# Weight splits, decay resets, a gate and GpSimd's share of the products in a three-phase decoder layer

## The chip, the cores and the metric

The kernel runs on one core of one Trainium2 chip. The metric is the device time of one execution in microseconds (us), taken as the median of several runs. The kernel before has a median of 4578.73 us over 3 runs (4569.02 to 4586.21).

## What is computed

One decoder layer on x of 16 rows (the batch) x 256 positions x 512 channels, in three steps, each followed by a residual sum and a layernorm:

```python
def _mamba(x, W_in, conv_w, conv_b, W_xproj, W_dt, b_dt, A_log, Dp, W_out):
    xc, z = jnp.split(x @ W_in, 2, axis=-1)              # 1024 channels each
    xc = _silu(conv(xc, conv_w) + conv_b)                # 4 taps along the positions
    x_dbl = xc @ W_xproj                                 # 1 + 16 + 16 columns
    delta = jax.nn.softplus(x_dbl[..., :1] @ W_dt + b_dt)
    Bp, Cp = x_dbl[..., 1:17], x_dbl[..., 17:]
    A = -jnp.exp(A_log)
    def step(h, inp):                                    # 1024 channels x 16 states
        d_t, B_t, C_t, x_t = inp
        h = jnp.exp(d_t[..., None] * A) * h + d_t[..., None] * B_t[:, None, :] * x_t[..., None]
        return h, jnp.einsum('bds,bs->bd', h, C_t)
    y = scan(step, 0, ...) + xc * Dp
    return (y * _silu(z)) @ W_out

x = _layernorm(x + _mamba(x, ...))
x = _layernorm(x + cross_attention(x, ctx, mask))        # 16 heads of 32
x = _layernorm(x + product_key_experts(x) + dense_ffn(x))
```

## The kernel before

Three phases run one after the other: `mamba_phase`, `cross_phase`, `expert_phase`. Each is written as five instruction streams, one per engine (TensorE is `nc.tensor`, ScalarE `nc.scalar`, VectorE `nc.vector`, GpSimd `nc.gpsimd`, SyncE issues the DMAs). An engine runs its stream strictly in order and waits at `wait_ge(semaphore, value)`; so the order of work is what is written by hand, and a wait holds back everything behind it on its engine.

**The mamba phase** runs `step(b, p)` for 16 rows b. A row is cut into 32 *units* (`UNITS`): unit n covers 128 of the 1024 channels (m = n // 4) and 4 of the 16 states, so its tiles are 128 x 1024 (4 states x 256 positions). For each unit:

- ScalarE makes the decay, four exponentials into one of two PSUM tiles (`decays`, L437, `NDECAY` = 2). It stands two units ahead, and needs the tile of the unit before the last to be free.
- GpSimd makes the input tile, u times B (`inputs`, L621), into one of eight slots of `h`. The tile u = delta x xc (`make_u`, L641) serves eight units; a row has four of them, the first two made in the row before (after input tiles 26 and 31), the others after input tiles 7 and 15.
- VectorE scans (`scan`, L545), 1024 elements per partition.
- Either VectorE multiplies the scanned tile by C right behind the scan (L552, written into the slot of `h`; the scan then went in place in PSUM), or GpSimd does (`product`, L630), three units behind its input tiles. `on_pool(unit)` says which. In what follows "product n" is that of unit n and "scan n" its scan.
- TensorE sums the four states into `y_acc` (`reduce`, L328), four units behind its own loop.

Between units VectorE does other work at fixed places of the row. A *reset* (L508) writes a large number into the first position of two channel blocks of delta, so that the decay of position 0 is zero; it waits for the u made of the same blocks, and ScalarE's decays of every eighth unit wait for it. A *gate* (L514) multiplies a finished `y_acc` by silu(z); TensorE's next sum into that tile waits for it. `low_x` (L556) makes the low half of x for the row after the next, `convolve` (L497) its convolution.

All big matrices are multiplied in two fp16 halves: ScalarE makes the high half of a weight or an activation, VectorE the low half from the fp32 value and the high one, and TensorE does three products. At a phase's start this *split* is done once for each weight, by the loads as they land: in the mamba phase w_in in four pieces (L444 high, L566 low), in the cross phase w_k, w_v, w_q, w_o, in the expert phase w_query (L1637 high, L1868 low). SyncE queues the loads of the first phase in this order: x of row 0, the four pieces of w_in, seven small tensors, w_out, x of row 1. `w_loaded` counts those behind w_in (8 loads) there, and masks and biases (5 loads) in the cross phase.

Ahead of the first row the streams wait and begin like this:

```python
# TensorE                          # ScalarE
pe.wait_ge(w_loaded, 16 * 8)       act.wait_ge(w_loaded, 16 * 8)
pe.wait_ge(w_lo, KD)               a_neg = exp(a_neg)              # L371
pe.wait_ge(set_up, N_SET_UP)       high_x(0, 0); w_in high x4; high_x(1, 1)
pe.wait_ge(y_skip, MI)
# VectorE: a_neg, conv_w, 8 x skip, low_x of rows 0 and 1, then w_in low x4
```

In the cross phase TensorE waits for five loads and all four splits ahead of its first product, and ScalarE and VectorE wait for the five loads ahead of everything. In the expert phase ScalarE's first instruction is the high half of w_query.

Of the kernel before, what the change touches and what calls it, by code (L numbers as in the profile page):

```python
# [18 lines left out]
MI = DI // P  # L19
# [25 lines left out]
def mamba_phase(nc, sems, args):  # L45
# [6 lines left out]
    with ExitStack() as ctx:  # L52
# [66 lines left out]
        def on_pool(unit):  # L119
            return unit % 8 in (1, 4, 6)  # L120
# [161 lines left out]
        def _(pe):  # L282
            pe.wait_ge(w_loaded, 16 * 8)
            pe.wait_ge(w_lo, KD)
            pe.wait_ge(set_up, N_SET_UP)
            pe.wait_ge(y_skip, MI)
# [47 lines left out]
            for kind, b, i, bank in first_groups:  # L334
                if bank in filled:
                    pe.wait_ge(*filled[bank])
                filled[bank] = emptied(kind, b, i)
                make(kind, b, b % 2, i, front[bank])
# [30 lines left out]
        def _(act):  # L369
            act.wait_ge(w_loaded, 16 * 8)  # L370
            nc.scalar.activation(a_neg[:], a_neg[:], ACT.Exp).then_inc(a_ready, 1)  # L371
            act.wait_ge(a_ready, 2)
            act.wait_ge(set_up, N_SET_UP)

# [67 lines left out]
            for c in range(KD):  # L442
                act.wait_ge(win_loaded[c], 16)
                nc.scalar.activation(w_in[:, 0, c], w_stage(c), ACT.Copy, scale=W_SCALE).then_inc(w_hi, 1)  # L444
            high_x(1, 1)
            for kind, b, i, bank in first_groups:
# [6 lines left out]

            for unit in range(2):
                decays(0, 0, unit)
# [27 lines left out]
        def _(dve):  # L483
            dve.wait_ge(a_ready, 1)
            nc.vector.tensor_scalar(a_neg[:], a_neg[:], -1.0, -1.0e-27, ALU.mult, ALU.min).then_inc(a_ready, 1)
            dve.wait_ge(w_loaded, 16 * 8)
            nc.vector.tensor_scalar(conv_w[:], conv_w[:], UNSCALE, None, ALU.mult).then_inc(conv_step, 1)
            dve.wait_ge(conv_step, 1)
            dve.wait_ge(set_up, N_SET_UP)

# [68 lines left out]

            for m in range(MI):  # L560
                nc.vector.tensor_scalar(skip[:, m, :], ident[:], d_skip[:, m:m + 1], None, ALU.mult).then_inc(y_skip, 1)
            low_x(0, 0)
            low_x(1, 1)
            for c in range(KD):
                dve.wait_ge(w_hi, c + 1)
                nc.vector.scalar_tensor_tensor(out=w_in[:, 1, c], in0=w_stage(c), scalar=W_SCALE, in1=w_in[:, 0, c],  # L566
                                               op0=ALU.mult, op1=ALU.subtract).then_inc(w_lo, 1)
            for i in range(4):
# [6 lines left out]
            def step(b, p):  # L575
                for unit in range(UNITS):
# [6 lines left out]
                    if unit in (15, 20, 30):  # L583
                        gate(b, p, {15: 0, 20: 1, 30: 2}[unit])
# [6 lines left out]
                    if unit in (26, 30) and ahead(b, 1):  # L591
                        reset(b + 1, 1 - p, (unit - 26) // 4)
# [1481 lines left out]
```

## Time and profile before

| | us |
|---|---|
| median of 3 runs (4569.02 to 4586.21) | 4578.73 |
| profiled execution | 4568.72 |
| its span on the core | 4566.9 |

Busy time by phase, from the windows of the profile:

| window (us) | PE | DVE | ACT | POOL |
|---|---|---|---|---|
| mamba, 0 to 2003 | 1726.77 | 1812.29 | 1260.99 | 1809.78 |
| cross, 2003 to 2799 | 709.47 | 563.48 | 429.57 | 290.37 |
| experts, 2799 to 4566 | 1657.16 | 1540.80 | 685.29 | 1149.32 |

PE is TensorE, DVE VectorE, ACT ScalarE, POOL GpSimd. A busy time is the sum of the durations of the engine's instructions in the window; the rest of the window the engine was idle, most often at a wait. Which wait ended last is told in the profile by what is put in brackets behind an instruction: the idle time ahead of it and the instruction that released it. Times in the views are us from the start of the span.

### The profile page before, as it was taken

What the parts mean: (1) busy time and instruction counts of PE and PEld (TensorE: products, weight loads), DVE (VectorE), ACT (ScalarE), POOL (GpSimd) and SP (SyncE); (2) the same over time, 40 slices, a digit from 0 to 9 for tenths busy, and PEclk for the clock granted to TensorE, in tenths of its full rate; (3) what the DMA queues carried; (4) which work ended last, traced back from release to release, by engine and by line L of the source; (5) the groups of instructions that cost most, each with busy time, mean ns of one, the idle gap of its engine ahead of it and who ended that gap; (6) DMA issues with size and microseconds to landing.
All of it is one profiled execution on the core that took longest, in us unless ns stands there. A gap on an engine that the chain in (4) does not pass through costs nothing. (4 is left out here: it accounts for less than half of the span.)

```text
span 4566.9 us, 71571 instructions
## 1 busy us (share of the span) xinstructions
PE 4093.4 (90%) x24960; PEld 2777.1 (61%) x24960; DVE 3916.6 (86%) x5620; ACT 2375.8 (52%) x4702; POOL 3249.5 (71%) x1560
## 2 busy tenths in 40 slices
PE   4898889999889888859999995999999999999998
PEld 3666667666666666636666663555555555555554
DVE  4999999999999999947777776889898989898996
ACT  4666666666666666626555553334343434343443
POOL 2999999999999999933334343666666666666665
PEclk8999999999999999979999997999999999999999
DMA  3111111111111111122222224223222322232222
GB/s 109 47 49 41 50 44 49 43 47 50 52 43 51 52 52 47 47 79 84 75 103 83 106 77 155 93 88 102 89 97 89 98 91 97 89 100 93 97 90 73
DMA packets 96642, 344.46 MB, mean 75 GB/s; under 512 B 10051, under 2 KB 10819, under 8 KB 95045
## 3 DMA queue, kind: packets, MB, share of 16 engines
q1 hardware_dynamic: 96324, 340.16, 21.7%
q8 instruction: 208, 3.41, 0.3%
q14 instruction: 110, 0.89, 0.1%
HBM read 297.66 MB, written 42.47 MB: 74 GB/s over the span
## 5 line engine op out<-in xcount | busy, mean ns | idle before, releaser
L621 POOL TENSOR_TENSOR h<-u,b_all 128x1024 f32<-128x1024 f32 x512 | 1195.7, 2359 | 12.5 <-PE y_acc L328 12.5
L437 ACT ACTIVATE decay<-delta,a_neg 128x256 f32<-128x256 f32 x2048 | 853.2, 463 | 651.1 <-DVE h L552 522.2
L328 PE MATMUL y_acc<-h,ident 128*128 128x256 f32 x4096 | 989.3, 393 | 127.1 <-POOL h L630 86.5
L328 PEld LDWEIGHTS y_acc<-h,ident 128*128 128x128 f32 x4096 | 786.4, 196 | 291.6 <-POOL h L630 100.6
L545 DVE TENSOR_TENSOR_SCAN decay<-decay,h 128x1024 f32<-128x1024 f32 x320 | 730.9, 2284 | 26.1 <-ACT decay L437 26.1
L1952 POOL TENSOR_TENSOR act_w<-act_w 128x1024 f32<-128x1024 f32 x128 | 315.6, 2466 | 500.4 <-ACT act_w L1625 500.4
L1189 POOL TENSOR_TENSOR e<-e,inv 128x1024 f32<-128x1024 f32 x128 | 242.3, 1893 | 488.2 <-DVE inv L1069 488.2
L630 POOL TENSOR_TENSOR h<-h,c_all 128x1024 f32<-128x1024 f32 x192 | 464.9, 2421 | 80.6 <-DVE h L545 80.6
L40 PE MATMUL front<-x_t,w_in 128*128 128x256 f16 x3072 | 382.3, 285 | 108.6 <-DVE conv L497 63.2
L1942 POOL TENSOR_TENSOR ex<-exp_xy 128x2048 f32<-128x2048 f32 x128 | 466.5, 3644 | 1.2 <-issue 1.2
L545 DVE TENSOR_TENSOR_SCAN h<-decay,h 128x1024 f32<-128x1024 f32 x192 | 438.2, 2282 | 31.7 <-ACT decay L437 30.8
L1788 DVE SCALAR_TENSOR_TENSOR act_w<-reach_ps,ex 128x512 f32<-128x512 f32 x512 | 328.7, 683 | 144.4 <-PE reach_ps L1520 122.5
L40 PEld LDWEIGHTS front<-x_t,w_in 128*128 128x128 f16 x3072 | 310.8, 102 | 183.4 <-DVE conv L497 74.7
L552 DVE TENSOR_TENSOR h<-decay,c_all 128x1024 f32<-128x1024 f32 x320 | 391.8, 1224 | 14.4
L1625 ACT ACTIVATE act_w<-act_w 128x2048 f32<-128x2048 f32 x128 | 244.7, 1912 | 278.8 <-DVE act_w L1806 278.7
L40 PE MATMUL out_ps<-w_ffn,hid_parts 128*128 128x512 f16 x1536 | 356.9, 383 | 0.0
L40 PE MATMUL up_ps<-f_x_t,w_ffn 128*128 128x256 f16 x3072 | 356.3, 272 | 0.0
L40 PE MATMUL out_ps<-up_e,w_exp 128*128 128x512 f16 x1536 | 352.5, 379 | 3.4 <-DVE w_exp L1861 3.4
L1006 ACT ACTIVATE e<-score_ps,shift,scale_b 128x256 f32<-128x256 f32 x512 | 283.7, 564 | 137.1 <-DVE shift L1064 137.1
L40 PE MATMUL dot_ps<-down_t,f_x_t 128*128 128x512 f16 x1536 | 352.5, 379 | 0.0
L1613 ACT ACTIVATE w_exp<-f_turn_ps 128x512 f16<-128x512 f32 x128 | 76.1, 595 | 494.5 <-PE f_turn_ps L1506 494.5
L40 PEld LDWEIGHTS up_ps<-f_x_t,w_ffn 128*128 128x128 f16 x3072 | 298.5, 98 | 55.6
(190 smaller groups left out, 6904.5 us busy)
## 6 DMA issues: line engine op xcount, KB each, us to landing
w_ffn<-w_late_parts SPq DMA_DIRECT2D x128, 1024.0 KB, 5.0
b_all<-bc SPq DMA_DIRECT2D x64, 512.0 KB, 3.8
c_all<-bc SPq DMA_DIRECT2D x64, 512.0 KB, 4.6
piece<-in_w_late SPq DMA_DIRECT2D x32, 512.0 KB, 4.4
w_late_parts<-piece_parts SPq DMA_DIRECT2D x32, 512.0 KB, 3.0
x_stage<-in_x_t SPq DMA_DIRECT2D x16, 512.0 KB, 5.6
x_tok<-in_x_tok SPq DMA_DIRECT2D x16, 512.0 KB, 3.4
x<-x_tok SPq DMA_DIRECT2D x16, 512.0 KB, 2.7
```

The lines of the kernel that those rows point to most:

```text
L40: mm = nc.tensor.matmul(out, lhs(a, c), rhs(b, c), start=(start and c == 0 and n == 0), stop=(stop and c == chunks - 1 and n == 2), skip_g ...
L328: mm = nc.tensor.matmul(y_acc[m // 2 % 2][:, m % 2, :], ident[:], h[:, h_slot(p, unit), s, :], start=False, stop=(unit % 8 == 7 and s == H ...
L437: last = nc.scalar.activation(decay[unit % NDECAY][:, s, :], delta[:, p, m, :], ACT.Exp, scale=a_neg[:, m, s0 + s:s0 + s + 1])
L545: nc.vector.tensor_tensor_scan(flat_h if on_pool(unit) else flat, flat, flat_h, 0.0, ALU.mult, ALU.add).then_inc(scan_done, 1)
L552: nc.vector.tensor_tensor(hu, a[:], c_all[:, s0:s0 + HS, :], ALU.mult).then_inc(hc_ready, 1)
L621: nc.gpsimd.tensor_tensor(h[:, h_slot(p, unit)], ub, b_all[:, s0:s0 + HS, :], ALU.mult).then_inc(bu_ready, 1)
L630: nc.gpsimd.tensor_tensor(hu, hu, c_all[:, s0:s0 + HS, :], ALU.mult).then_inc(ph_ready, 1)
L1006: ins = nc.scalar.activation(e[:, u % 4, n, :], score_ps[u % 2][:, n, :], ACT.Exp, bias=shift[:, p, u, n:n + 1], scale=scale_b[:, p, 0, qt ...
L1625: nc.scalar.activation(act_w[:, i % 2], act_w[:, i % 2], ACT.Silu).then_inc(silu_ready, 1)
L1788: ins = nc.vector.scalar_tensor_tensor(out=act_w[:, i % 2, hh].rearrange("p x y -> p (x y)"), in0=reach_ps[k][:], scalar=TOP + 0.5, in1=ex ...
L1942: nc.gpsimd.tensor_tensor(ex[:, i % 2], exp_xy[:, t, :, q * QX:(q + 1) * QX].unsqueeze(3).to_broadcast([P, PH, QX, NK]), exp_xy[:, t, :, X ...
L1952: nc.gpsimd.tensor_tensor(w[:, 0:2], w[:, 0:2], w[:, 2:4], ALU.add).then_inc(half_ready, 1)
```

## The change

In the mamba phase GpSimd multiplies units 1, 5 and 7 of each eight instead of 1, 4 and 6 (12 of 32 in both). The gate of the row's first `y_acc` stands ahead of scan 13 instead of scan 15. The two resets for the next row stand ahead of scans 28 and 31 instead of 26 and 30.

At the start of the mamba phase, ScalarE and VectorE split w_in ahead of the wait for the other loads; a_neg, conv_w and skip are made behind that, and TensorE waits for them at its first x_dbl product, not ahead of the first w_in product. In the cross phase each kind of product waits for its own split only, and ScalarE and VectorE wait for masks and biases behind the splits. In the expert phase the high half of w_query stands behind the first emptied tile of turned x on ScalarE, and its low half between the two low halves of x on VectorE.

```diff
         def on_pool(unit):
-            return unit % 8 in (1, 4, 6)
+            return unit % 8 in (1, 5, 7)
...
         @block.tensor
-            pe.wait_ge(w_loaded, 16 * 8)
             pe.wait_ge(w_lo, KD)
-            pe.wait_ge(set_up, N_SET_UP)
-            pe.wait_ge(y_skip, MI)
...
+                if kind == "xdbl":
+                    pe.wait_ge(w_loaded, 16 * 8)
+                    pe.wait_ge(set_up, N_SET_UP)
+                    pe.wait_ge(y_skip, MI)
                 make(kind, b, b % 2, i, front[bank])
...
         @block.scalar
-            act.wait_ge(w_loaded, 16 * 8)
-            nc.scalar.activation(a_neg[:], a_neg[:], ACT.Exp).then_inc(a_ready, 1)
-            act.wait_ge(a_ready, 2)
-            act.wait_ge(set_up, N_SET_UP)
...
                 nc.scalar.activation(w_in[:, 0, c], w_stage(c), ACT.Copy, scale=W_SCALE).then_inc(w_hi, 1)
+            act.wait_ge(w_loaded, 16 * 8)
+            nc.scalar.activation(a_neg[:], a_neg[:], ACT.Exp).then_inc(a_ready, 1)
             high_x(1, 1)
+            act.wait_ge(conv_step, 1)
...
+            act.wait_ge(a_ready, 2)
             for unit in range(2):
                 decays(0, 0, unit)
...
-                    if unit in (15, 20, 30):
-                        gate(b, p, {15: 0, 20: 1, 30: 2}[unit])
+                    if unit in (13, 20, 30):
+                        gate(b, p, {13: 0, 20: 1, 30: 2}[unit])
...
-                    if unit in (26, 30) and ahead(b, 1):
-                        reset(b + 1, 1 - p, (unit - 26) // 4)
+                    if unit in (28, 31) and ahead(b, 1):
+                        reset(b + 1, 1 - p, (unit - 28) // 3)
```

The cross phase, TensorE:

```diff
-            pe.wait_ge(w_loaded, 16 * 5)
-            pe.wait_ge(split_lo, len(weights))
-            pe.wait_ge(set_up, 3)
...
+                if is_zero(b):
+                    pe.wait_ge(*{"xt": (set_up, 3), "k": (split_lo, 1), "v": (split_lo, 2), "q": (split_lo, 3),
+                                 "o": (split_lo, 4)}[kind])
```

The expert phase, ScalarE and VectorE:

```diff
-            act.wait_ge(w_staged, 16)
-            nc.scalar.activation(w_query[:, 0].rearrange("p c n -> p (c n)"), ex[:, 0].rearrange("p h x y -> p (h x y)"),
-                                 ACT.Copy, scale=W_SCALE).then_inc(stage_hi, 1)
...
+                if (kind, i) == ("xt", 0):
+                    act.wait_ge(w_staged, 16)
+                    nc.scalar.activation(w_query[:, 0].rearrange("p c n -> p (c n)"),
...
-            for i in range(TT):
-                low_x(0, 0, i)
+            low_x(0, 0, 0)
             dve.wait_ge(stage_hi, 1)
...
+            low_x(0, 0, 1)
```

VectorE at the start of the mamba phase; before:

```order
L485 TENSOR_SCALAR a_neg<-a_neg 128x128
L487 TENSOR_SCALAR conv_w<-conv_w 128x32
L561 TENSOR_SCALAR skip<-ident,d_skip 128x128 x8
L556 SCALAR_TENSOR_TENSOR x_t<-x_stage,x_t 128x1024 x2
L566 SCALAR_TENSOR_TENSOR w_in<-h,w_in 128x2048 x4
L497 SCALAR_TENSOR_TENSOR conv<-front0,conv_w,conv 128x253 x2
```

and after:

```order
L549 SCALAR_TENSOR_TENSOR x_t<-x_stage,x_t 128x1024
L555 SCALAR_TENSOR_TENSOR w_in<-h,w_in 128x2048 x4
L558 TENSOR_SCALAR conv_w<-conv_w 128x32
L561 TENSOR_SCALAR a_neg<-a_neg 128x128
L565 TENSOR_SCALAR skip<-ident,d_skip 128x128 x8
L549 SCALAR_TENSOR_TENSOR x_t<-x_stage,x_t 128x1024
L490 SCALAR_TENSOR_TENSOR conv<-front0,conv_w,conv 128x253 x2
```

The split of w_in (L566 before, L555 after) stands ahead of everything that needs the small loads, and x of row 1 behind them.

GpSimd from input tile 27 of row 0 to the u for units 16 to 23 of row 1 (L621, L620 after, is an input tile; L630, L629 after, a product; L641, L640 after, a tile u). The first row stands for tiles 27 and 28. Before, the products are 25, 28, 30 of row 0 and 1, 4 of row 1:

```order
L621 TENSOR_TENSOR h<-u,b_all 128x1024 x2
L630 TENSOR_TENSOR h<-h,c_all 128x1024
L621 TENSOR_TENSOR h<-u,b_all 128x1024 x3
L630 TENSOR_TENSOR h<-h,c_all 128x1024
L641 TENSOR_TENSOR u<-delta,xc 128x512
L621 TENSOR_TENSOR h<-u,b_all 128x1024 x2
L630 TENSOR_TENSOR h<-h,c_all 128x1024
L621 TENSOR_TENSOR h<-u,b_all 128x1024 x3
L630 TENSOR_TENSOR h<-h,c_all 128x1024
L621 TENSOR_TENSOR h<-u,b_all 128x1024 x3
L630 TENSOR_TENSOR h<-h,c_all 128x1024
L641 TENSOR_TENSOR u<-delta,xc 128x512
```

After, they are 25, 29, 31 of row 0 and 1 of row 1:

```order
L620 TENSOR_TENSOR h<-u,b_all 128x1024 x2
L629 TENSOR_TENSOR h<-h,c_all 128x1024
L620 TENSOR_TENSOR h<-u,b_all 128x1024 x3
L640 TENSOR_TENSOR u<-delta,xc 128x512
L620 TENSOR_TENSOR h<-u,b_all 128x1024
L629 TENSOR_TENSOR h<-h,c_all 128x1024
L620 TENSOR_TENSOR h<-u,b_all 128x1024 x2
L629 TENSOR_TENSOR h<-h,c_all 128x1024
L620 TENSOR_TENSOR h<-u,b_all 128x1024 x2
L629 TENSOR_TENSOR h<-h,c_all 128x1024
L620 TENSOR_TENSOR h<-u,b_all 128x1024 x3
L640 TENSOR_TENSOR u<-delta,xc 128x512
```

One product fewer stands ahead of each of the two u tiles. The products 28, 30 and 4 are VectorE's now, and 29, 31 and 5 GpSimd's, of which 5 stands behind the last u.

VectorE from scan 12 of row 1 on (L545, L538 after, is a scan; L552, L545 after, a product; L508, L501 after, a reset; L514, L507 after, a gate; x_t is the low half of x); before:

```order
L545 SCALAR_TENSOR_TENSOR h<-decay0,h 128x1024
L556 SCALAR_TENSOR_TENSOR x_t<-x_stage,x_t 128x1024
L545 SCALAR_TENSOR_TENSOR decay1<-decay1,h 128x1024
L552 TENSOR_TENSOR h<-decay1,c_all 128x1024
L508 MEMSET delta 128x2
L545 SCALAR_TENSOR_TENSOR h<-decay0,h 128x1024
L514 TENSOR_TENSOR xc<-y_acc0,z_silu 128x512
```

and after:

```order
L538 SCALAR_TENSOR_TENSOR decay0<-decay0,h 128x1024
L545 TENSOR_TENSOR h<-decay0,c_all 128x1024
L507 TENSOR_TENSOR xc<-y_acc0,z_silu 128x512
L549 SCALAR_TENSOR_TENSOR x_t<-x_stage,x_t 128x1024
L538 SCALAR_TENSOR_TENSOR h<-decay1,h 128x1024
L501 MEMSET delta 128x2
L538 SCALAR_TENSOR_TENSOR decay0<-decay0,h 128x1024
```

Between scans 12 and 13 VectorE now has product 12 and the gate beside the low half of x, and scan 13 is followed by no product of its own.

## Rows read from the trace of the kernel before

**Rows 1.** Windows: a middle row of the mamba phase, busy us (instructions) by engine.

```profile
448.22:567.19 118.97, 106.31 (x529) 80.76 (x529) 112.15 (x97) 77.99 (x160) 113.23 (x53) 0.97 0.14 50
```

**Rows 2.** Waits of VectorE, 95 to 1990 us: total us, times, longest.

```profile
DVE delta L508 <- POOL u L641: 30.0, 18, 3.9
DVE decay L545 <- ACT decay L437: 26.1, 31, 2.5
```

**Rows 3.** Timeline of VectorE, row 2 of 16: start, us, line, operation, [idle <-releaser].

```profile
356.27 0.06 DVE L508 MEMSET delta<- 128x2 f32 x1 [1.65 <-POOL u L641]
...
380.06 1.20 DVE L556 SCALAR_TENSOR_TENSOR x_t<-x_stage,x_t 128x1024 f16<-128x1024 f32 x1
382.61 2.30 DVE L545 TENSOR_TENSOR_SCAN decay<-decay,h 128x1024 f32<-128x1024 f32 x1 [1.35 <-ACT decay L437]
...
386.09 2.28 DVE L545 TENSOR_TENSOR_SCAN h<-decay,h 128x1024 f32<-128x1024 f32 x1
388.30 0.67 DVE L514 TENSOR_TENSOR xc<-y_acc,z_silu 128x512 f32<-128x512 f32 x1
```

**Rows 4.** Timeline of GpSimd, the same row.

```profile
352.63 2.35 POOL L630 TENSOR_TENSOR h<-h,c_all 128x1024 f32<-128x1024 f32 x1
354.94 1.26 POOL L641 TENSOR_TENSOR u<-delta,xc 128x512 f32<-128x512 f32 x1
...
380.22 3.24 POOL L630 TENSOR_TENSOR h<-h,c_all 128x1024 f32<-128x1024 f32 x1 [0.23 <-DVE h L545]
...
444.93 2.34 POOL L630 TENSOR_TENSOR h<-h,c_all 128x1024 f32<-128x1024 f32 x1 [4.86 <-DVE h L545]
```

**Rows 5.** Timeline of ScalarE, VectorE and TensorE, start of the kernel.

```profile
20.27 0.31 ACT L371 ACTIVATE a_neg<-a_neg 128x128 f32<-128x128 f32 x1 [18.24 <-DMA w_out<-in_w_out]
...
21.84 7.29 ACT L444 ACTIVATE w_in<-h 128x2048 f16<-128x2048 f32 x4
...
31.25 8.89 DVE L566 SCALAR_TENSOR_TENSOR w_in<-h,w_in 128x2048 f16<-128x2048 f32 x4
...
40.24 6.66 PE L40 MATMUL front<-x_t,w_in 128*128 128x256 f16 x48 [40.24 <-DVE w_in L566]
...
45.37 5.31 DVE L497 SCALAR_TENSOR_TENSOR conv<-front,conv_w,conv 128x253 f32<-128x253 f32 x12 [5.23 <-ACT conv L382]
```

**Rows 6.** Timeline of ScalarE, start of the second phase.

```profile
2022.54 1.06 ACT L977 ACTIVATE ctx_parts<-ctx_t 128x1024 f16<-128x1024 f32 x1 [19.44 <-DMA b_o<-in_b_o]
...
2037.18 0.47 ACT L989 ACTIVATE k_t<-misc,b_k 128x256 f32<-128x256 f32 x1 [6.38 <-PE misc L40]
```

**Rows 7.** ScalarE, VectorE and TensorE, start of the third phase.

```profile
2806.06 1.91 ACT L1637 ACTIVATE w_query<-ex 128x2048 f16<-128x2048 f32 x1 [20.12 <-DMA ex<-in_w_query]
...
2811.62 2.28 DVE L1868 SCALAR_TENSOR_TENSOR w_query<-ex,w_query 128x2048 f16<-128x2048 f32 x1
...
2814.01 4.66 PE L40 MATMUL f_turn_ps<-f_x_t,w_query 128*128 128x256 f16 x24 [3.66 <-DVE w_query L1868]
```

**Rows 8.** Timeline of ScalarE and TensorE, row 2, around unit 13.

```profile
372.90 1.67 ACT L437 ACTIVATE decay<-delta,a_neg 128x256 f32<-128x256 f32 x4 [3.05 <-DVE h L552]
...
380.91 1.67 ACT L437 ACTIVATE decay<-delta,a_neg 128x256 f32<-128x256 f32 x4
...
373.34 3.62 PE L328 MATMUL y_acc<-h,ident 128*128 128x256 f32 x16
...
381.95 3.62 PE L328 MATMUL y_acc<-h,ident 128*128 128x256 f32 x16
```

**Rows 9.** DMA issues: tile, engine, operation, count, KB each, median us to landing.

```profile
c_all<-bc SPq DMA_DIRECT2D x64, 512.0 KB, 4.6
```

**Rows 10.** Timeline of VectorE and GpSimd, row 0 (two rows) and row 14.

```profile
137.78 7.15 DVE L556 SCALAR_TENSOR_TENSOR x_t<-x_stage,x_t 128x1024 f16<-128x1024 f32 x1
...
145.65 4.66 POOL L621 TENSOR_TENSOR h<-u,b_all 128x1024 f32<-128x1024 f32 x2 [1.79 <-PE y_acc L328]
...
1870.79 0.06 DVE L508 MEMSET delta<- 128x2 f32 x1 [3.95 <-POOL u L641]
```

More of the change, by code:

```diff
@@ L483, in _ @@
         def _(dve):
[L484 to L489, printed above, removed]
             def convolve(b, i, bank):
@@ L557, in low_x @@
                                                op0=ALU.mult, op1=ALU.subtract).then_inc(x_lo, 1)
-            for m in range(MI):
-                nc.vector.tensor_scalar(skip[:, m, :], ident[:], d_skip[:, m:m + 1], None, ALU.mult).then_inc(y_skip, 1)
             low_x(0, 0)
-            low_x(1, 1)
             for c in range(KD):
@@ L567, in _ @@
                                                op0=ALU.mult, op1=ALU.subtract).then_inc(w_lo, 1)
+            dve.wait_ge(w_loaded, 16 * 8)
+            nc.vector.tensor_scalar(conv_w[:], conv_w[:], UNSCALE, None, ALU.mult).then_inc(conv_step, 1)
+            dve.wait_ge(conv_step, 1)
+            dve.wait_ge(a_ready, 1)
+            nc.vector.tensor_scalar(a_neg[:], a_neg[:], -1.0, -1.0e-27, ALU.mult, ALU.min).then_inc(a_ready, 1)
+            dve.wait_ge(set_up, N_SET_UP)
+            for m in range(MI):
+                nc.vector.tensor_scalar(skip[:, m, :], ident[:], d_skip[:, m:m + 1], None, ALU.mult).then_inc(y_skip, 1)
+            low_x(1, 1)
             for i in range(4):
@@ L969, in _ @@
         def _(act):
-            act.wait_ge(w_loaded, 16 * 5)
             def high_ctx(b):
@@ L1015, in _ @@
                 nc.scalar.activation(w[:, 0], w_stage[:, n], ACT.Copy, scale=W_SCALE).then_inc(split_hi, 1)
+            act.wait_ge(w_loaded, 16 * 5)
             for _, kind, off, i in groups:
@@ L1048, in _ @@
         def _(dve):
-            dve.wait_ge(w_loaded, 16 * 5)
-            nc.vector.tensor_scalar(scale[:], mask[:], 0, float(HD) ** -0.5, ALU.not_equal, ALU.mult).then_inc(scale_ready, 1)
-            dve.wait_ge(scale_ready, 1)
             def scales(b, p):
@@ L1125, in _ @@
                 low_part(split_hi, n + 1, w[:, 1], w_stage[:, n], w[:, 0], split_lo, W_SCALE)
+            dve.wait_ge(w_loaded, 16 * 5)
+            nc.vector.tensor_scalar(scale[:], mask[:], 0, float(HD) ** -0.5, ALU.not_equal, ALU.mult).then_inc(scale_ready, 1)
+            dve.wait_ge(scale_ready, 1)
             for _, kind, off, i in groups:
@@ L1643, in _ @@
                     empty(kind, 0, 0, i)
+                if (kind, i) == ("xt", 0):
+                    act.wait_ge(w_staged, 16)
+                    nc.scalar.activation(w_query[:, 0].rearrange("p c n -> p (c n)"),
+                                         ex[:, 0].rearrange("p h x y -> p (h x y)"), ACT.Copy,
+                                         scale=W_SCALE).then_inc(stage_hi, 1)
             def step(b, p, first, last):
```

## The prediction

> **What bounds the kernel now.** I read the profile in this order: busy time of one middle row of the mamba phase, whom VectorE waits for in that phase, the timeline of one such row on four engines, then the timelines of the three phase starts.
>
> The middle rows repeat to 0.01 us: 118.97 us each, with VectorE busy 112.15 and GpSimd 113.23 [rows 1]. Both engines are nearly full and neither is quite, so a row's length is set by the places where one waits for the other. VectorE's waits are few [rows 2]: 30.0 us for the tile u of GpSimd (18 times), and ScalarE's decays, of which one line alone has 26.1. In one row they sit at the reset ahead of unit 6 (1.65 us, for u) and at unit 13 (1.35 us, for decays) [rows 3]; the other 2.4 us near units 19 and 20 come from the softplus on ScalarE. GpSimd meanwhile idles 4.86 us ahead of product 28, which VectorE has not scanned [rows 4]. So the path alternates: VectorE from the reset of unit 6 to scan 28, GpSimd from product 28 to the next row's third u, then VectorE again.
>
> The phase starts are idle time. The first product starts at 40.24 us and the first convolution at 45.37, because ScalarE's first instruction waits for the last weight (20.27) and every split stands behind it [rows 5]. The second phase starts the same way [rows 6], the third has a smaller case [rows 7].
>
> M is the end of VectorE's product 10 in a row: 372.85, where ScalarE's next decays start [rows 8]. A unit costs VectorE 3.48 us if it multiplies it (382.61 to 386.09) and 2.21 if GpSimd does (386.09 to 388.30) [rows 3].
>
> **The change, part by part.**
>
> *Start.* The four w_in loads queue ahead of w_out, which lands last, at 20.27 [rows 5]. 6.9 MB come in some 18 us, and 2.25 MB of it stand behind w_in, so I place the fourth w_in at 14.4. ScalarE's split of it takes 7.29/4 = 1.8 and VectorE's low part 8.89/4 = 2.2 [rows 5]: TensorE starts at 18.5. The convolution came 5.13 after that: 23.6. By then conv_w is scaled (20.8), and the second x tile, queued behind w_out, is split on both engines (21.6, and some 2.3 for both halves: 23.9). So 45.37 becomes 24.0: **-21.4** (bounds -17, if x lands late, and -21.6).
>
> *Which units GpSimd multiplies.* It stays at 12 per row, and so does each engine's work; only places move. Two matter.
>
> (a) The reset at unit 6. Before, GpSimd did 12 full instructions (2.31 us from one start to the next, 352.63 to 354.94 [rows 4]) and two u from scan 28's end to this u's end. Now the first u is made earlier, VectorE multiplies unit 28, and GpSimd first waits for scan 29: products 29, 31, 1 and seven input tiles, ten instructions, then u: 10 x 2.31 + 1.26 = 24.4 us. VectorE took from scan 29's end (444.93 + 2.21 = 447.1) to the reset (356.27 - 1.65 + 118.97 = 473.6) 26.5 us, and has one product (1.27) less to do there: 25.2. The 1.65 us go, with 0.8 to spare. Rows 1 to 14: 14 x 1.67, and 0.4 in row 0: **-23.8** (bounds 0 and -26).
>
> (b) Unit 13. ScalarE's decays are ready at 380.91 + 1.67, 9.7 after M [rows 8]. VectorE now has product 12 (1.27) and the moved gate (0.58) ahead of them, 1.85 against a wait of 1.35 [rows 3]: the wait is filled with work that stood behind it. What is late next is x_t's low part, by 0.15 (below). Rows 1 to 13: 13 x 1.2. Row 0: 2.7, as its low part took 7.15, and GpSimd's pause at 143.86 comes one product sooner. Rows 14 and 15: nothing, since no convolution is left on VectorE there and GpSimd sets the pace (3.95 us for u [rows 10]). **-18.3** (bounds +15 and -21).
>
> What the moves touch, and what hides it. The gate at 13 needs TensorE's sum of unit 7, which ended at 373.34 + 3.62, 4.1 after M [rows 8]; the gate stands 8.5 after M (380.06 [rows 3] plus product 12). The resets at 28 and 31 wait for u tiles made behind GpSimd's input tiles 26 and 31, after which GpSimd idled 4.86 us. GpSimd gets one new pause: input tile 16 needs TensorE's sum of unit 8, at 381.95 plus half of 3.62 [rows 8], and product 12 no longer fills that time; some 1.7 us, taken out of the 4.86. The last quarter of c_all is now freed by product 31, 9.3 us after scan 29, and lands 4.6 later [rows 9]; VectorE uses it at 17.8. On SyncE only the loads behind that one move, by 2 us. In the phase's tail, product 31 takes 2.35 instead of 1.22, against a u ready 0.3 sooner: 0, within 2.
>
> *The low part and GpSimd.* x_t's low part (line 556) reads two SBUF tiles. In row 0 it lasted 7.15 us, until GpSimd paused at 143.86 [rows 10]; in a middle row it lasts 1.20 and starts just ahead of product 12, which then lasts 3.24 instead of 2.35 [rows 3, 4]. Now that product is gone: u of unit 6 ends 17.4 before M, nine instructions later GpSimd is at tile 14 (M + 3.4), and with tiles 14, 15 and u it is busy until M + 9.3. VectorE arrives at M + 9.1, and the pause until M + 10.9 lets it in. Hence 0.15.
>
> The Trainium skill (SBUF — State Buffer, Who interferes with whom) says that a VectorE instruction with two SBUF inputs and a GpSimd instruction that reads SBUF exclude each other, and the later one waits until the first has finished. By that rule a row can lose the rest of one GpSimd instruction, as in the second rival; row 0 lost 5.95 us, more than one instruction, so the trace is the harsher.
>
> *Second phase.* k's first product can run once w_k is split, and its emptying then waits only for the biases: 2022.54, where it came at 2037.18 [rows 6]. The four splits, in the order of the loads, end before what needs them. **-14.6** (bounds -10 and -14.7).
>
> *Third phase.* The low part of w_query can start at 2806.06 + 1.91 = 2807.97 instead of 2811.62; it takes 2.28, then x's second half 0.7: TensorE starts at 2810.9 instead of 2814.01 [rows 7]. **-3.1** (bounds 0 and -3.2).
>
> Sum: -21.4 - 23.8 - 18.3 - 14.6 - 3.1 = -81.2. The profiled execution took 4568.72 us, so 4487.5 on its scale. The three runs have a median 10.0 above it and a lowest 0.3 above; I add 3.5: **4491 us**.
>
> **The rivals.**
>
> 1. *GpSimd still late at unit 6.* The spare 0.8 us is a difference of two chains of 25. If GpSimd loses over 2.5 us a row more than I count (the rest of its wait for scan 29, and the spare), the wait stays. For it: GpSimd is busy 113.23 of a row that is to last 116. Against: 0.89 of that is what it loses to the low part now. Price 23.8: 4515.
>
> 2. *The low part waits for one GpSimd instruction in every row*: up to 2.36 in 13 rows, 31 us: 4522. For it: the margin is a few tenths. Against: the pause behind it, which hangs on TensorE and ScalarE's silu, not on GpSimd. This is what the page above allows.
>
> 3. *Slower: the low part waits for the whole train* of tiles 14, 15, u and 16, 3 x 2.31 + 1.27 = 8.2 us, in 14 rows: 4491 + 113 = 4604. It decides once GpSimd reaches tile 14 at M + 9 instead of M + 3.4; from 5.8 us a row on, the change loses. For it: row 0's 7.15. Against: VectorE itself waits at unit 6 until u is made, so GpSimd can't fall that far behind it.
>
> 4. *The starts move less*: the loads moved ahead slow the queue, and the first phase gains 10, the second 5: 4512.
>
> **How the numbers follow.** Forecast 0.70, rival 1 0.10, rival 2 0.07, rival 3 0.03, rival 4 0.07, and 0.03 that several small waits eat the gain. The forecast's own range is 4480 to 4502; with rivals 1, 2 and 4 it is 4474 to 4524. A measurement of this kernel can tell about 0.5% (23 us) from no change: faster, below 4556, 0.94; within it 0.03; slower 0.03.
>
> **What would show it.** First convolution at 24 us; a middle row of 115.9 us; in middle rows no VectorE wait for u and none for decays at unit 13, the 2.4 us near units 19 and 20 still there; a low part of 1.2 to 1.5 us; first k_t right after the last bias lands. The prediction is wrong if a row stays above 117.5, or if the low part lasts over 2 us in most rows.

## The result and the profile after

The changed kernel takes 4532.63 us (median of 10 runs, 4507.20 to 4554.58) against 4570.44 for the kernel before (10 runs on the same chips): a ratio of 0.9916, interval 0.9890 to 0.9943. It is faster, by 38 us. The forecast was 4491, range 4474 to 4524: the sign is right, the gain (88 us) was put at more than twice its size.

The profiled execution took 4527.24 us, its span is 4525.4. The windows of the three phases (us, then busy us and instructions of PE, PEld, DVE, ACT and POOL, granted clock of TensorE, DMA share, GB/s); the first is taken to end where VectorE's last shift starts, the second at the first transpose of the third:

```profile
0.00:1974.23 1974.23, 1741.51 (x8448) 1321.86 (x8448) 1811.33 (x1532) 1265.12 (x2566) 1813.02 (x841) 0.95 0.14 51
1974.23:2763.60 789.37, 710.91 (x6528) 484.29 (x6529) 564.36 (x1015) 431.64 (x1270) 294.17 (x173) 0.96 0.26 94
2763.60:4525.40 1761.80, 1658.32 (x9984) 985.25 (x9984) 1541.70 (x3073) 685.27 (x866) 1145.90 (x547) 0.99 0.29 96
```

| phase | before | after | difference | forecast |
|---|---|---|---|---|
| mamba | 2001.33 | 1974.23 | -27.1 | -63.5 |
| cross | 802.39 | 789.37 | -13.0 | -14.6 |
| experts | 1763.18 | 1761.80 | -1.4 | -3.1 |

Nearly all that is missing is missing in the first phase, and not in its start. The timelines of the three starts (those of before are [rows 5 to 7]):

```profile
18.70 7.03 PE L40 MATMUL front<-x_t,w_in 128*128 128x256 f16 x48 [18.70 <-DVE w_in L555]
...
24.26 5.28 DVE L490 SCALAR_TENSOR_TENSOR conv<-front,conv_w,conv 128x253 f32<-128x253 f32 x12 [0.45 <-ACT conv L378]
...
1996.40 0.47 ACT L986 ACTIVATE k_t<-misc,b_k 128x256 f32<-128x256 f32 x1 [1.85 <-DMA b_o<-in_b_o]
...
2770.93 5.28 PE L40 MATMUL f_turn_ps<-f_x_t,w_query 128*128 128x256 f16 x24 [3.71 <-DVE f_x_t L1846]
```

TensorE starts at 18.70 (forecast 18.5), the first convolution at 24.26 (24.0), and the first k_t waits for the last bias only, as forecast.

The rest of the first phase is its rows. As a row's mark I take VectorE's first statistics (the MEMSET of m_shift ahead of unit 11). The 15 distances between the 16 marks, and under those of after by how much TensorE's granted clock was short in the stretch from 27 to 20 us ahead of the mark at which the row starts (sum over windows of 1 us of 1 less the granted clock, in us):

```
row      1      2      3      4      5      6      7      8      9      10     11     12     13     14     15
before   118.87 118.98 118.98 118.99 118.97 118.97 118.96 118.96 118.97 118.98 119.01 118.96 118.90 113.49 82.95
after    116.57 116.55 119.40 119.43 119.46 119.46 119.45 116.55 116.55 116.55 118.21 119.34 119.41 117.43 86.38
clock    0      0      3.4    3.4    3.4    3.4    3.4    0      0      0      1.7    3.4    3.4    3.4    0
```

There are two kinds of row now, one 2.4 us shorter than before and one 0.4 longer; which of them a row is goes with the clock, row by row. Summed: up to the first mark -24.9 (start -21.1, row 0 -3.8), rows 1 to 13 -9.6 (forecast -37.3), rows 14 and 15 with the tail +7.4 (forecast -1.7).

VectorE's waits in the rows, which answer to [rows 2]:

```profile
DVE m_shift L526 <- POOL rstd L647: 46.3, 15, 3.3
DVE x_tok L513 <- PE front L311: 16.2, 9, 2.0
DVE decay L538 <- ACT decay L433: 7.5, 16, 2.0
DVE decay L538 <- POOL h L620: 3.3, 2, 2.3
DVE delta L501 <- POOL u L640: 3.0, 1, 3.0
DVE h L538 <- ACT decay L433: 2.7, 2, 2.2
```

The waits for u (18 times) and for decays at unit 13 are gone, as forecast. Two that did not exist stand in their place: for rstd, which GpSimd makes behind input tile 19 and VectorE needs at unit 18, in every row; and for TensorE's projection, in the long rows and in row 14.

A short row, a long one and row 14 (windows, columns as above):

```profile
1172.27:1288.82 116.55, 106.61 (x530) 80.91 (x528) 112.00 (x97) 78.27 (x161) 113.51 (x53) 0.97 0.14 51
697.35:816.81 119.46, 109.48 (x530) 83.19 (x529) 112.72 (x96) 78.39 (x161) 113.35 (x53) 0.94 0.14 50
1762.33:1879.76 117.43, 102.99 (x447) 76.41 (x446) 101.59 (x72) 73.78 (x152) 111.98 (x53) 0.94 0.13 45
```

VectorE and GpSimd are as busy in a short row as in [rows 1]; in a long row it is TensorE that has 2.9 us more. Its timeline, and VectorE's, around the mark of a long row (697.35) and of a short one (1172.27):

```profile
671.43 5.30 PE L40 MATMUL front<-x_t,w_in 128*128 128x256 f16 x24 [3.22 <-ACT z_silu L384]
...
702.84 3.60 PE L311 MATMUL front<-w_out,xc 128*128 128x512 f32 x8
706.27 2.97 PE L325 MATMUL y_acc<-h,ident 128*128 128x256 f32 x13
...
706.47 0.69 DVE L513 TENSOR_TENSOR x_tok<-x_tok,front 128x512 f32<-128x512 f32 x1 [1.96 <-PE front L311]
...
1146.35 2.79 PE L40 MATMUL front<-x_t,w_in 128*128 128x256 f16 x24 [0.55 <-ACT z_silu L384]
...
1174.85 3.60 PE L311 MATMUL front<-w_out,xc 128*128 128x512 f32 x8
1178.28 3.62 PE L325 MATMUL y_acc<-h,ident 128*128 128x256 f32 x16
...
1179.35 0.68 DVE L513 TENSOR_TENSOR x_tok<-x_tok,front 128x512 f32<-128x512 f32 x1
```

The first PE row is the third product for z, which waits until ScalarE has emptied its bank. From there to the end of the projection (the start of the sum behind it) TensorE works without a break: 31.93 us in the short row, 34.84 in the long one. It ends 1.07 ahead of VectorE in the one and 1.96 after VectorE has begun to wait in the other. The clock in the same place, long row first (the granted clock is the third number from the end):

```profile
671.00:679.00 8.00, 7.57 (x34) 5.80 (x35) 7.79 (x6) 5.39 (x13) 8.00 (x5) 0.60 0.31 101
...
1146.00:1154.00 8.00, 7.66 (x48) 6.81 (x49) 7.79 (x6) 5.31 (x13) 8.00 (x4) 1.00 0.26 95
```

In the long row TensorE waited 3.22 us, and ran most of the 8 us behind that at the lower of its two levels (1.2 GHz); in the short row it had waited 0.55 and ran at 2.4 GHz. The product itself starts 25.92 us ahead of the mark in both.

TensorE also waits some 50 and 40 us ahead of the mark, for the products of units 25 and 28. Its timeline there, and the 8 us behind each of these waits, long row first:

```profile
647.29 8.50 PE L325 MATMUL y_acc<-h,ident 128*128 128x256 f32 x24 [2.88 <-POOL h L629]
...
657.24 1.99 PE L325 MATMUL y_acc<-h,ident 128*128 128x256 f32 x8 [1.02 <-DVE h L545]
...
1122.23 5.85 PE L325 MATMUL y_acc<-h,ident 128*128 128x256 f32 x24 [2.90 <-POOL h L629]
...
1132.16 3.78 PE L325 MATMUL y_acc<-h,ident 128*128 128x256 f32 x8 [3.64 <-DVE h L545]
```

```profile
647.00:655.00 8.00, 7.71 (x22) 6.28 (x23) 7.89 (x11) 3.34 (x8) 7.86 (x5) 0.59 0.47 163
657.00:665.00 8.00, 7.74 (x52) 6.49 (x53) 7.97 (x7) 4.88 (x12) 6.42 (x4) 1.00 0.43 151
1122.00:1130.00 8.00, 6.14 (x26) 4.77 (x26) 7.89 (x11) 3.35 (x8) 7.86 (x5) 1.00 0.43 156
1132.00:1140.00 8.00, 7.84 (x35) 5.99 (x36) 7.97 (x7) 4.96 (x12) 6.46 (x4) 0.61 0.46 147
```

Each sum starts at the same place in both rows, 50.0 to 50.1 and 40.1 us ahead of the mark. The two waits for product 25 are equally long (2.88 and 2.90 us); the clock fell behind the one and not behind the other. In the short row it fell behind the wait for product 28, which slowed TensorE, so that it came 2.7 us later to the third product for z and found little left to wait for. In the long row it came there early, waited, and the clock fell at the head of the chain that VectorE waits for. So both kinds of row have their stretches at the lower clock; what differs is where they lie. Why the clock falls behind one wait in one row and behind another in the next isn't shown.

### The profile page after: what moved, and what is told of

Same layout as the page of the kernel before. It is cut to its first block and busy times, and to the rows that moved or that the text cites. A ratio compares the mean times of both kernels' runs of the same rounds, so it can differ in the third digit from the quotient of the medians.

```text
span 4525.4 us, 71567 instructions
## 1 busy us (share of the span) xinstructions
PE 4110.7 (91%) x24960; PEld 2791.4 (62%) x24960; DVE 3917.4 (87%) x5620; ACT 2382.0 (53%) x4702; POOL 3253.1 (72%) x1560
## 5 line engine op out<-in xcount | busy, mean ns | idle before, releaser
L620 POOL TENSOR_TENSOR h<-u,b_all 128x1024 f32<-128x1024 f32 x512 | 1198.1, 2359 | 45.1 <-PE y_acc L325 44.7
L325 PEld LDWEIGHTS y_acc<-h,ident 128*128 128x128 f32 x4096 | 798.1, 199 | 267.8 <-POOL h L629 95.6
L538 DVE TENSOR_TENSOR_SCAN decay<-decay,h 128x1024 f32<-128x1024 f32 x320 | 731.8, 2287 | 11.5 <-ACT decay L433 7.8
L629 POOL TENSOR_TENSOR h<-h,c_all 128x1024 f32<-128x1024 f32 x192 | 453.0, 2359 | 35.5 <-DVE h L538 35.5
L538 DVE TENSOR_TENSOR_SCAN h<-decay,h 128x1024 f32<-128x1024 f32 x192 | 437.8, 2280 | 3.9 <-ACT decay L433 2.7
L545 DVE TENSOR_TENSOR h<-decay,c_all 128x1024 f32<-128x1024 f32 x320 | 391.9, 1225 | 14.3
```

The source lines that it names most:

```text
L325: mm = nc.tensor.matmul(y_acc[m // 2 % 2][:, m % 2, :], ident[:], h[:, h_slot(p, unit), s, :], start=False, stop=(unit % 8 == 7 and s == H ...
L538: nc.vector.tensor_tensor_scan(flat_h if on_pool(unit) else flat, flat, flat_h, 0.0, ALU.mult, ALU.add).then_inc(scan_done, 1)
L545: nc.vector.tensor_tensor(hu, a[:], c_all[:, s0:s0 + HS, :], ALU.mult).then_inc(hc_ready, 1)
L620: nc.gpsimd.tensor_tensor(h[:, h_slot(p, unit)], ub, b_all[:, s0:s0 + HS, :], ALU.mult).then_inc(bu_ready, 1)
L629: nc.gpsimd.tensor_tensor(hu, hu, c_all[:, s0:s0 + HS, :], ALU.mult).then_inc(ph_ready, 1)
```

## The experiments

Each started from the changed kernel unless said otherwise. First phase and rows are those of the profiled execution; the ratio is to the kernel before on the same chip. The profiled execution lies within 7 us of the median, but for "units alone", where it is the longest of five (4554.42).

| run | median us | ratio | first phase | rows 1 to 13 |
|---|---|---|---|---|
| changed kernel | 4532.63 | 0.9916 (0.9890 to 0.9943) | 1974.23 | 5 of 116.55, 1 of 118.21, 7 of 119.4 |
| starts alone | 4535.62 | 0.9927 (0.9898 to 0.9956) | 1979.75 | 118.97 |
| rstd earlier | 4506.52 | 0.9872 (0.9839 to 0.9904) | 1952.61 | 11 of 116.55, 116.83, 118.21 |
| filling, 10 and 12 | 4532.52 | 0.9920 (0.9896 to 0.9945) | 1996.70 | 119.46 |
| both of these | 4530.73 | 0.9914 (0.9890 to 0.9938) | 1994.68 | 119.46 |
| units alone | 4521.23 | 0.9901 (0.9864 to 0.9938) | 1987.23 | 2 of 116.6, 1 of 118.24, 10 of 119.4 |
| gate and resets alone | 4542.79 | 0.9937 (0.9918 to 0.9956) | 1986.85 | 119.4 |
| filling, 6 and 4 | 4493.99 | 0.9836 (0.9800 to 0.9872) | 1955.62 | 10 of 116.56, 3 of 117.3 to 117.7 |
| projection earlier | 4517.06 | 0.9871 (0.9822 to 0.9919) | 1972.84 | 5 of 116.55, 2 of 118.2, 6 of 119.4 |
| filling 6 and 4, rstd | 4488.89 | 0.9813 (0.9769 to 0.9857) | 1950.29 | 9 of 116.55, 4 of 116.8 to 117.6 |
| the same, softplus | 4472.44 | 0.9777 (0.9733 to 0.9821) | 1937.97 | 115.5 and 116.5 in turn |
| filling, 6 and 0 | 4519.53 | 0.9883 (0.9839 to 0.9928) | 1955.21 | 11 of 116.55, 2 of 118.21 |
| filling, 0 and 6 | 4530.18 | 0.9897 (0.9853 to 0.9942) | 1970.48 | 117.1 and 118.3 in turn |

**What the starts gave.** All three row edits undone:

```diff
-            return unit % 8 in (1, 5, 7)
+            return unit % 8 in (1, 4, 6)
-                    if unit in (13, 20, 30):
+                    if unit in (15, 20, 30):
-                    if unit in (28, 31) and ahead(b, 1):
+                    if unit in (26, 30) and ahead(b, 1):
```

> Only the three phase starts are changed; GpSimd's units, the gate and the resets stay as before. Theory A (the starts gave nearly all of what the change gained, the rows almost nothing): the first convolution at 24.3 us, rows of 118.97 us as before, the first phase shorter by 21, the second by 13, the third by 1 to 2; together -36, a ratio of 0.992. Rival (the starts were paid back later, and the rows gave the gain): rows of 118.97 and a total within 15 us of before.

```profile
DVE h L538 <- ACT decay L433: 30.8, 15, 2.1
DVE delta L501 <- POOL u L640: 29.9, 18, 4.0
DVE decay L538 <- ACT decay L433: 25.7, 30, 2.6
```

These are VectorE's waits of [rows 2], unchanged, rows of 118.97, and a first phase shorter by 21.6. The starts alone give 0.9927, the whole change 0.9916: its row part is worth next to nothing as it stands (5.5 us of the profiled first phase; the two intervals overlap).

**The new wait for rstd.**

```diff
-                    if unit == 19 and not behind(b, 1):
+                    if unit == 17 and not behind(b, 1):
                         inverse_std(b - 1)
```

> The changed kernel with GpSimd's two small instructions for rstd behind input tile 17 instead of 19. Theory A (product 5, now behind the last u, holds rstd up, and VectorE waits for it): the wait of 3.0 to 3.3 us per row ahead of unit 18 is gone, the old wait for decays behind the softplus (2.4) is back, so rows of 116.55 become 115.9 and rows of 119.4 become 118.8, and the last two rows lose 2 us each: -10 to -15 us against the changed kernel. Rival (rstd is late because GpSimd as a whole is late, and the next thing that GpSimd makes is late by as much): the wait moves to a later tile of GpSimd, no change.

```profile
DVE decay L538 <- ACT decay L433: 48.0, 31, 2.1
```

The wait for rstd is gone, and ScalarE's decays behind the softplus are late by as much: 1.19 and 2.05 in a row, 3.24 together, not the 2.4 of before. So short rows stay at 116.55. VectorE comes to unit 18 earlier than before, and two engines are late there by the same amount, one behind the other. Only the last two rows gain (114.56 and 83.72). The time fell further than expected since 11 of the 13 rows were short here: ahead of each of them the clock fell behind the wait for product 28. Why it did so more often than in the changed kernel, this run doesn't show.

**TensorE's clock, first attempt.** A tile of zeros (`nil`, written once at the start) is multiplied and added to an open sum where TensorE waits:

```diff
+            def fill(m, n):
+                for _ in range(n):
+                    nc.tensor.matmul(y_acc[m // 2 % 2][:, m % 2, :], nil[:],
+                                     skip[:, 0:2, :].rearrange("p m t -> p (m t)"), start=False, stop=False,
+                                     skip_group_check=True)
...
+                if unit == 25:
+                    fill(m, 10)
                 pe.wait_ge(*multiplied(b, unit))
...
+                        if (unit, kind) == (3, "z") and not behind(b, 1):
+                            fill(MI - 1, 12)
```

> The changed kernel with matmuls on a tile of zeros that TensorE does while it waits in two places of each row: 10 ahead of the sum of unit 25, 12 ahead of the third product for z; they add zero to an open sum. Theory A (rows are 119.4 instead of 116.55 where TensorE, after each of these two waits, runs 8 us at a granted clock of 0.5, 6.8 us lost in place of 3.4): the granted clock stays at 1.00 in these stretches, all middle rows come to 116.5 or less, VectorE's wait of 1.9 for TensorE's projection is gone: -20 to -27 us against the profiled run of the changed kernel. Rival (the long rows come from GpSimd and from the low half of x, TensorE's clock only shows with them): rows of both kinds stay, and the total is the same or up to 10 us longer.

```profile
652.57 4.48 PE L319 MATMUL y_acc<-skip,nil 128*128 128x256 f32 x20
...
677.49 5.34 PE L319 MATMUL y_acc<-skip,nil 128*128 128x256 f32 x24
```

All rows became 119.46, which looks like the rival. But each such product took 0.44 us where I had counted 0.22 (it leaves two records, x20 for 10), so the fillings were longer than the waits (2.9 and 3.2) and delayed TensorE by about what the clock had cost. VectorE waits 1.96 us for the projection as in the long rows, though the product for z runs at 1.00 here: a late TensorE is enough for a row of 119.46. On what the clock does to the changed kernel the run tells nothing. With rstd moved as well:

> Both edits: rstd behind input tile 17, and the matmuls on zeros in TensorE's two waits. Theory A: the two gains add, rows of 115.9 us throughout, 35 us below the profiled run of the changed kernel, some 4490 us, which is what was forecast for the change itself. Rival: with TensorE kept at its clock the order of rstd is worth nothing, or the other way about, and the total is that of the better of the two alone.

119.46 again: where TensorE's chain sets the row, rstd is worth nothing.

**The clock, filled to size.** Six and four products:

```diff
-                    fill(m, 10)
+                    fill(m, 6)
-                            fill(MI - 1, 12)
+                            fill(MI - 1, 4)
```

> The changed kernel with fewer matmuls on zeros than in the run before: 6 (2.6 us) ahead of the sum of unit 25, where TensorE waits 2.9, and 4 (1.7 us) ahead of the third product for z, where it waits 0.6 in rows of 116.55 and 3.2 in rows of 119.4. In the run before 10 and 12 took 4.5 and 5.3 us, longer than the waits that they were to fill, so that it told nothing on the clock. Theory A (a row is 119.4 where the product for z and what follows, 31.9 us of TensorE's work at the full clock up to the end of the projection, begin at a granted clock of 0.5 behind an idle stretch): without the idle stretch the clock stays at 1.00 there, and all middle rows come to 116.5 to 117. Rival (the two kinds of row have another cause, with TensorE's clock as its result): rows of 119.4 among them, or all of them.

```profile
1134.26 1.89 PE L319 MATMUL y_acc<-skip,nil 128*128 128x256 f32 x8
1136.25 2.79 PE L40 MATMUL front<-x_t,w_in 128*128 128x256 f16 x24
```

```profile
1130.00:1138.00 8.00, 7.91 (x57) 6.71 (x56) 7.90 (x5) 5.67 (x14) 8.00 (x4) 1.00 0.48 171
```

```profile
DVE m_shift L537 <- POOL rstd L659: 45.6, 15, 3.3
...
DVE x_tok L524 <- PE front L312: 0.2, 1, 0.2
```

The timeline, the window and the waits: the third product for z runs at 1.00 and takes 2.79, the wait for the projection has fallen from 16.2 to 0.2 us, and no row is over 117.7. TensorE does more work than before, and the first phase is 18.6 us shorter than in the changed kernel. The median is lower by 39 us; part of that is the second phase, which the fillings don't touch (last section). The four runs lie within 5.8 us, those of the changed kernel within 47. This answers the rival: with idle time alone taken away, the long rows go. In the three rows over 117 the clock lost 3.4 us behind the wait for product 28, which isn't filled, in the others 1.7 or nothing.

Which of the two waits matters was asked with one filling at a time.

> Only the first filling: 6 matmuls on zeros ahead of the sum of unit 25, none ahead of the third product for z. Theory A (a row's length follows the clock of the third product for z): rows where that product starts at 1.00 last 116.55, rows where it starts at 0.5 last 118.2 to 119.4, and the wait ahead of it decides which; with the first wait filled TensorE's half-clock stretch lies some 41 us ahead of the row's tenth unit and TensorE is busy up to that product, so most rows are 116.55: 4494 to 4505. Rival: without the second filling the wait ahead of that product comes back in every row, and with it rows of 118 to 119.4: 4520 or more.

Eleven rows of 116.55 and two of 118.21. Ahead of each of these two, and of no other, the clock is short by 1.7 us at the product for z, behind the old wait; the first of them:

```profile
902.80 4.29 PE L40 MATMUL front<-x_t,w_in 128*128 128x256 f16 x24 [3.21 <-ACT z_silu L395]
```

The first phase is as short as with both fillings (1955.21). The time is not, and the 4494 to 4505 expected did not come: the second phase lasted 796.56, of which more below.

> Only the second filling, 6 matmuls on zeros (2.6 us) ahead of the third product for z. Theory A: rows that were 119.4 keep 0.6 us of the wait and run the product at 1.00, so 116.6 to 117; rows that were 116.55 had 0.6 us of wait there, so TensorE's chain is 2 us later and they come to 117.6: 4500 to 4510. Rival (the clock in that place follows the earlier stretch at half clock, not the wait): the product still runs at 0.5, rows of 119.4.

In every row that product runs at 1.00 and no row is longer than 118.5, but the filling delays it: 117.1 and 118.3 in turn, where 116.6 to 117.6 were expected. The rest of the time is again the second phase (798.76).

**Parts of the row edit.**

```diff
-                    if unit in (13, 20, 30):
+                    if unit in (15, 20, 30):
-                    if unit in (28, 31) and ahead(b, 1):
+                    if unit in (26, 30) and ahead(b, 1):
```

> The changed kernel with the gate back at unit 15 and the resets back at 26 and 30: only GpSimd's units and the phase starts are changed. Theory A (the units alone do what the row part of the change does: product 4 gone ahead of the reset, product 12 into the wait at unit 13, product 5 ahead of rstd): the wait at unit 6 (1.65) is gone, the wait for rstd (3.0) is there, rows of 116.6 and 119.4 as in the changed kernel, the time within 15 us of it. Rival (the gate's move is needed, as 0.1 us of the wait at unit 13 stays without it, and TensorE's sum into the freed tile comes 3 us later): rows of 117 or more, and a time 10 to 20 us above the changed kernel.

GpSimd's units alone make the two kinds of row and the wait for rstd (2.67). Moving the gate and the resets adds nothing to it that shows: either kind of row is as long without. That ten rows are long here and seven in the changed kernel are counts of one execution each.

```diff
-            return unit % 8 in (1, 5, 7)
+            return unit % 8 in (1, 4, 6)
```

> The changed kernel with GpSimd's units back at 1, 4, 6: only the gate, the resets and the phase starts are changed. Theory A: the wait at unit 6 stays, the gate fills 0.58 of the wait of 1.35 at unit 13, no wait for rstd, so rows of 118.97 - 0.58 = 118.4: 8 us below the kernel with the starts alone (4535), 4527. Rival (the path alternates, and what VectorE saves at 13 it waits at unit 6, where GpSimd sets the pace): rows of 118.97, 4535.

Neither. The gate fills the wait at unit 13, and the rows are 0.4 us longer than before. The timelines of VectorE and GpSimd at that place:

```profile
717.79 3.02 DVE L549 SCALAR_TENSOR_TENSOR x_t<-x_stage,x_t 128x1024 f16<-128x1024 f32 x1
```

```profile
717.37 2.36 POOL L629 TENSOR_TENSOR h<-h,c_all 128x1024 f32<-128x1024 f32 x1 [0.19 <-DVE h L538]
```

The gate puts the low part of x just behind the start of GpSimd's product 12; it lasts until 720.81, 1.08 after that product's end at 719.73, where it took 1.20 in [rows 3]. The Trainium skill (SBUF — State Buffer, Who interferes with whom) says that a VectorE instruction with two SBUF inputs and a GpSimd instruction that reads SBUF exclude each other until the first is done; the trace agrees here, the low part takes its own 1.1 to 1.2 us once the product is over. It is the second rival's mechanism. With the new units, product 12 is not GpSimd's, and the low part takes 1.22 in short rows and 1.84 in long ones.

**A shorter chain.**

```diff
-            (7, "proj", -1, 0, 0), (8, "proj", -1, 1, 0), (9, "proj", -1, 2, 1), (10, "proj", -1, 3, 1),
+            (7, "proj", -1, 0, 0), (7, "proj", -1, 1, 0), (8, "proj", -1, 2, 1), (9, "proj", -1, 3, 1),
```

> The changed kernel with three of the four parts of TensorE's projection one unit earlier (units 7, 7, 8, 9 in place of 7, 8, 9, 10), so that one sum of 1.73 us less stands ahead of its end. Theory A (VectorE's wait of 1.9 for the projection in the long rows is the end of TensorE's chain from the third product for z): rows of 119.4 come to 117.7, rows of 116.55 stay, 10 to 15 us below the changed kernel's profiled run if as many rows are long. Rival (the sums that now stand behind the projection hold GpSimd's input tiles up, which waits for them already): GpSimd's waits for sums grow by 1.7 and with them VectorE's for rstd, so rows of 116.55 become 117 to 118, the total is the same or longer.

The rival holds in the long rows: the wait for the projection falls from 1.96 to 0.2, and waits for u at unit 14 (1.42) and for rstd (3.35) take its place; they stay at 119.4. TensorE's lateness goes two ways, through the projection to VectorE and through the summed slots of h to GpSimd (0.50, 2.81 and 0.77 of waiting in a long row of the changed kernel); shortening one leaves the other.

**What then limits a row.** Fillings of 6 and 4 with rstd early:

> The matmuls on zeros (6 and 4) together with rstd behind input tile 17. Theory A: in the middle rows the wait for decays behind the softplus (1.2 + 2.05) takes the place of the wait for rstd, as in the run with rstd alone, so they stay at 116.55; the last two rows lose 2.9 and 2.7: 4494 - 5.5 = 4488. Rival: the middle rows fall too, to 115.9, since the softplus starts earlier where TensorE keeps its clock: 4480.

4488.89, as expected, but not row by row: four middle rows are 116.8 to 117.6, and of the last two rows only the last gains (86.84 to 84.26), as the fillings alone had brought row 14 to 114.66 already. And with ScalarE's second softplus pass a unit later:

```diff
-                    if unit == 18 and ahead(b, 1):
+                    if unit == 19 and ahead(b, 1):
                         softplus_log(b + 1)
```

> The same with ScalarE's second softplus pass one unit later (19 instead of 18), so that one unit of decays stands between its two passes. Theory A (with rstd early the path of a middle row runs through ScalarE's two passes and their table loads, some 6.4 us on end): VectorE's two waits of 3.2 in all fall by 0.5 to 1.5, rows of 115.0 to 116.0, 4470 to 4482. Rival (the decays behind the pass wait as long, only one unit later): rows of 116.55, the same as the run before it.

```profile
DVE decay L549 <- ACT decay L444: 20.4, 17, 1.8
DVE conv L501 <- ACT conv L389: 9.3, 13, 0.8
```

4472.44, the best of all that ran, 2.2% below the kernel before: the wait for decays falls from 3.2 us a row to 1.4 or 1.6, a new one of 0.7 appears, and every second row is 115.5. The others stay at 116.5, where all were expected between 115 and 116; ahead of them the clock lost 3.4 us behind the wait for product 28, ahead of the shorter ones at most 1.7. The first phase takes 1937.97; the forecast for the change alone came to 1937.8, but that it is met here is chance: this kernel has three edits more.

## Why the prediction was wrong, point by point

- *Start*, -21.4: right, -21.1 at the first convolution, -21.6 with the starts alone.
- *Second phase*, -14.6: the mechanism right, -13.0 (both profiled executions have two slow rows there, see the last section). *Third phase*, -3.1: -1.4 of the phase; TensorE's first product starts 2.96 earlier against the first transpose, but then takes 5.28 instead of 4.66.
- *(a), unit 6*: the wait is gone in every middle row; u is ready 0.6 us ahead of the reset, where 0.8 was counted. *(b), unit 13*: gone too. *The low part*: 1.22 in short rows. Rivals 1, 2 and 3 did not come about, nor did 4.
- **The step that failed** is the sentence "only places move. Two matter", and with it the turn from these waits into time: 13 rows of 118.97 - 2.87 = 116.1, or 37.3 us (the 115.9 named there as a sign takes off 3.0). There are two more places.
- The first is small. Product 5 left the stretch ahead of the last u, as I counted, and so went behind it, where rstd stands: five products between that u and rstd instead of four. VectorE waits 3.0 at unit 18, which covers the 2.4 that I expected two units later. With rstd early the decays are late by 3.24. Either way a short row is 116.55: 0.45 above the forecast, 6 us in 13 rows.
- The second is TensorE, and it is the larger part. The long rows cost 22 us (7 of some 2.9, one of 1.7) and row 14 another 4. The prediction follows TensorE's sums where they free a tile for the gate or for GpSimd, and not its 106.3 us of a row [rows 1] up to the projection, which VectorE takes up. In the kernel before the sum behind the projection starts at 373.34 [rows 8], and VectorE's statistics took it up at 376.25 (the row below this point): 2.9 us to spare. The change takes 3.0 us out of VectorE's path. A short row has 1.07 left, which pays for no stretch at the lower clock. And the change moves TensorE's waits. Before, it waited some 4.8 us for product 28, the clock fell behind that in every row, some 41 us ahead of the mark, and the third product for z always ran at full clock. Now the waits are 2.9 for product 25, 1.0 to 3.6 for product 28 and 0.6 to 3.2 ahead of that product, which stands at the head of the chain.

```profile
376.25 0.68 DVE L520 TENSOR_TENSOR x_tok<-x_tok,front 128x512 f32<-128x512 f32 x1
```

- *Rows 14 and 15*, -1.7: +7.4. Row 14 has 4.94 us of GpSimd's waits for TensorE's sums, from the same stretch, where it had 0.95; with the clock kept up it takes 114.66. Row 15 waits 2.61 for rstd in place of 0.76 for decays, VectorE has one product (1.27) more ahead of the last scan, and the last product is GpSimd's (0.35).
- What would show the steps was well chosen: a row above 117.5 was named as the sign of failure. The chances were not. No rival had TensorE late; "several small waits eat the gain" had 0.03.

## What to carry to other kernels

When two engines take turns in setting a loop's length, draw the chain of the third as well, from the wait that it leaves to the place where its result is taken up, and compare the spare time there with what the change removes. An engine that is 90% busy has its idle time somewhere: ask what comes right behind it, since on TensorE that work may run at half the clock. A filling has to fit the wait; measure one product before counting them.

## What the runs showed of the hardware

TensorE's clock fell to 0.50 behind waits of 2.4 to 3.6 us, which cost 1.7 or 3.4 us each time, but not behind every such wait: 2.88 us for product 25 was followed by 0.59 over 8 us in one row, 2.90 by 1.00 in another. Where it falls decides the row. The changed kernel, units alone, rstd earlier, projection earlier and the first filling alone have 65 middle rows. Wherever one is 118.2 or longer, the clock kept up behind the wait for product 28 and fell behind a wait of 3.2 us ahead of the third product for z; wherever one is below 117, it fell behind the former, and the latter was 2.1 us or less. So rows with the same program differ by up to 2.9 us for that alone.

The Trainium skill (TensorE: Matmul & The Clock Gate, HAM oscillation — how this bites in real kernels) describes a loop whose TensorE waits in every period and starts each burst at the lower clock. The trace agrees in part: every middle row of the changed kernel loses 3.4 us or more to the clock within 53 us ahead of its mark, but not every burst behind a wait starts so.

The second phase, whose rows the change leaves alone, has two kinds of row as well. Windows of two of them in the changed kernel, and TensorE's timeline at the start of the first:

```profile
2197.97:2249.79 51.82, 49.76 (x436) 34.64 (x437) 34.67 (x64) 26.74 (x80) 18.11 (x10) 0.92 0.24 82
2435.87:2480.14 44.27, 43.41 (x410) 29.77 (x409) 34.52 (x64) 26.28 (x79) 18.12 (x10) 1.00 0.27 98
```

```profile
2199.61 2.08 PE L903 MATMUL score_ps<-k_t,q_t 32*128 32x256 f32 x8 [5.27 <-issue]
```

TensorE stood 5.27 us at the loop's head without a wait that the profile shows, and then ran at a granted clock of 0.57 for 8 us. Such a row costs 6 to 7 us. There were two in the profiled execution of before, two in that of the changed kernel, four with the units alone and none with both fillings; with the first filling alone there were five of 48.6 to 50.2, behind waits of 3.7 to 3.9 for ScalarE. Of the 32 us between the profiled executions of the changed kernel and the one with fillings of 6 and 4 some 14 are here (789.37 against 774.97). Over all traces, the five kernels with both fillings have no such row and a second phase of 771.5 to 775.0; the other nine have one to five and 783.6 to 803.5. So what the fillings gave in all is not owed to the rows of the first phase alone, though their edits are there. Why a kernel has many or few of these rows wasn't tried.
